# First attention: the order of TensorE's work inside a step (chunk, prior's bands, value product, score, score)

**Profile.** One profiled execution on the slowest core, in us unless ns is written; L12 is line 12 of the kernel. 1 busy time (PEld: TensorE's weight loads), 2 busy tenths in 40 slices (PEclk: granted clock), 3 DMA queues, 4 the chain that ended last, 5 costly groups with the idle time before them and its releaser, 6 DMA issues. The chain is left out here.

```text
span 1087.5 us, 20254 instructions; the slowest of 8 cores (1084.6 to 1087.5 us)
## 1 busy us (share of the span) xinstructions
PE 980.9 (90%) x7618; PEld 559.7 (51%) x7618; DVE 825.4 (76%) x1877; ACT 613.3 (56%) x1061; POOL 315.0 (29%) x295
## 2 busy tenths in 40 slices
PE   4799999999999999999999887889688988897888
PEld 2442232343333333333333575777678866776787
DVE  6884676868877888778772368999877489998884
ACT  3443554746665666666657344777663346776642
POOL 2650030000000000000000146888522058884330
PEclk9995799999999999999999988999899999998999
DMA  7420021101111300111100036454520144535100
GB/s 215 133 80 24 2 48 29 30 4 30 30 30 29 88 24 10 28 29 30 30 7 7 14 86 148 101 131 96 137 66 8 38 102 114 137 92 132 37 15 30
DMA packets 54368, 65.89 MB, mean 61 GB/s; under 512 B 15331, under 2 KB 36030, under 8 KB 54206
## 3 DMA queue, kind: packets, MB, share of 16 engines
q1 hardware_dynamic: 54270, 64.59, 22.9%
HBM read 29.70 MB, written 6.17 MB: 33 GB/s over the span
## 5 line engine op out<-in xcount | busy, mean ns | idle before, releaser
L665 ACT ACTIVATE a_pr<-a_w 128x1024 f32<-128x1024 f32 (+1 forms) x288 | 281.1, 977 | 207.7 <-PE a_w L498 160.0
L785 DVE TENSOR_REDUCE a_mx<-a_b 128x1 f32<-128x512 f32 x335 | 228.2, 690 | 66.0 <-PE a_b L475 64.0
L475 PE MATMUL a_b<-a_kp,a_qp 96*128 96x512 bf16 x550 | 212.9, 399 | 7.7 <-DVE a_bo L924 3.2
L512 PE MATMUL a_po<-a_pr,a_v 128*32 128x288 f32 x2048 | 182.3, 428 | 1.4 <-ACT a_pr L665 1.2
L493 PE MATMUL a_w<-a_qp,a_kp 99*128 99x512 bf16 (+3 forms) x768 | 179.2, 336 | 2.9 <-DMA a_qp<-a_row 2.9
L792 DVE CUSTOM_DVE_ANT_0 a_junk<-a_b,a_gw 128x512 bf16<-128x512 f32 x184 | 127.2, 691 | 40.4 <-PE a_b L475 36.4
L966 POOL CAST a_pk<-a_nm 128x9 bf16<-128x9 f32 x16 | 3.1, 194 | 439.1 <-DVE a_nm L798 421.3
L475 PEld LDWEIGHTS a_b<-a_kp,a_qp 96*128 96x128 bf16 x550 | 50.5, 96 | 142.2 <-issue 115.1
L493 PEld LDWEIGHTS a_w<-a_qp,a_kp 99*128 99x128 bf16 x768 | 71.5, 100 | 66.2 <-issue 17.6
L1722 POOL TENSOR_TENSOR l_p<-l_p,l_rc 128x512 f32<-128x512 f32 (+1 forms) x72 | 99.0, 1400 | 19.5 <-DVE l_rc L1611 19.5
L1475 ACT ACTIVATE l_p<-l_p,l_nm 128x256 f32<-128x256 f32 (+1 forms) x144 | 71.1, 495 | 44.7 <-DVE l_nm L1604 44.5
(11 more groups left out here) (257 smaller groups left out, 1627.6 us busy)
## 6 DMA issues: line engine op xcount, KB each, us to landing
l_keys<-l_queries SPq DMA_DIRECT2D x114, 128.0 KB, 2.4
l_queries<-l_queries SPq DMA_DIRECT2D x76, 128.0 KB, 2.4
k_parts<-raw SPq DMA_DIRECT2D x8, 384.0 KB, 2.6
a_kp<-k_parts SPq DMA_DIRECT2D x16, 192.0 KB, 3.4
raw<-in_wqkv SPq DMA_DIRECT2D x6, 512.0 KB, 4.7
raw<-in_w SPq DMA_DIRECT2D x2, 1408.0 KB, 8.5
l_tab<-in_rotary SPq DMA_DIRECT2D x19, 128.0 KB, 2.4
xk<-in_x SPq DMA_DIRECT2D x4, 512.0 KB, 5.5
```

The source lines that it names most:

```text
L475: eng.matmul(bk, qp[s][0:96, qb * 128:qb * 128 + 128], kp[s][0:96, c * 512:c * 512 + 512], start=True, stop=True).then_inc(full, 1)
L512: m = eng.matmul(po[32 * j:32 * j + 32, 0:NP4], v[:, kb, g, :], pr[:, o:o + NP4], start=kb == 0, stop=kb == NK - 1, skip_group_check=True)
L665: t = eng.activation(pr[:, o:o + w], wide[n % 2][:, 0:w], ACT.Exp, scale=0.25)
L785: t = eng.tensor_reduce(mx[g % 2][:, qb, c:c + 1], banks[i], X, ALU.max)
```

**Starting point.**

- measured time, median: 1100.72 us
- profiled execution: span of the slowest core: 1087.5 us (cores 1084.6 to 1087.5)
- value products, first to last matmul: 89.1 to 605.9 us
- TensorE matmul busy, 240 to 540 us: 60.00, 60.00, 59.98, 60.00, 60.00 of each 60 us, granted clock 1.00
- VectorE busy, the same stretches: 49.02, 47.75, 48.57, 47.76, 48.12 us
- ScalarE busy, the same stretches: 37.05, 36.76, 36.88, 36.85, 37.10 us
- exponentials that waited last for a band matmul, 60 to 560 us: 158 times
- exponentials that waited last for a chunk's own matmul, 60 to 560 us: 67 times

**Reference program.**

```python
# first attention: 4 sequences, L = 2048 tokens, width 256, 16 heads of 16
x = L0_attn_x
h = layernorm(x)
Q, K, V = heads(h @ Wq.T + bq), heads(h @ Wk.T + bk), heads(h @ Wv.T + bv)
scores = Q @ K.T / sqrt(16) + prior_lambda * gaussian_mask(2048)   # the mask is a narrow band around the diagonal
x = x + (softmax(scores) @ V) @ Wo.T + bo
# then layernorm and two layers of local attention and gated feed-forward, which the change leaves alone
```

**Patch.** Both score banks of a step now follow the value product. The other engines' programs, the banks and the waits' counts are the same; VectorE takes the banks in the same order.

```diff
@@ -602,13 +602,10 @@
         for n in range(-LEAD, NS + 3):
             if 0 <= n < NS:
                 chunk(n)
-            banks_now = list(first_pass(n))
-            for what in banks_now[:1]:
-                scores(*what)
             while done < HA * NK and done < blocks_done(max(n, 0)):
                 values_product(done)
                 done += 1
-            for what in banks_now[1:]:
+            for what in first_pass(n):
                 scores(*what)
             if n in units:
                 work[units[n][0]](units[n])
```

**Outcome.** The kernel took 1054.77 us, median of 4 runs (1045.95 to 1062.18), against 1099.99 us of the old order, median of its 4 runs.

A forecast was written before the change was run, and what follows sets the result against it. TensorE was taken to bound the first attention. Fewer switches were to save 25 us and new waits to cost 7 us, middle 18 us, shaded to 13 us: 1088 us, range 1070 to 1103.

The forecast's parts named there:

- the place: First attention, on TensorE's own path: 16 to 34 us, middle 25 us, saved in steps with bands and a value product.
- the saving of a step: In each first-attention step with bands and a value product, fewer column-width switches save between 0.09 and 0.19 us.
- the clock of the first head: First attention: TensorE was read as busy in every stretch from 240 to 540 us at full clock; no clock term was given.
- The switches: Band steps: each way twice, to 32 columns about 0.10 us, back some 0.09 us; one of each goes, or only one.
- the bands' own time: In a band step the bands held 0.18 us for at most 150 columns, some 0.09 us of it read as switching back.
- The number of steps: First attention: about 202 of 288 steps have bands, and 180 of these a value product.
- The new waits: After two steps a head without value product: a stall of 0.1 to 0.35 us, 32 times, taken as 7 us.
- The shading: Middle gain of 18 us cut to 13 us, as the price of bands next to a value product was unseen.
- a fifth and more: First attention, 240 to 540 us: the time VectorE and ScalarE were read to have to spare.

**Why the prediction was wrong.**

The time was forecast at 1088 us, 1070 to 1103, and measured at 1054.77. The direction and the place were right; the gain was forecast at 13 us and was 45. Three terms of the sum failed: the saving of a step was taken too small, the clock of the first head was put at nothing, and the result was shaded down without evidence.

**The main cause.** The bands, small matmuls on 32 columns of weights, used to stand alone between full-width matmuls. Now they run beside the value product, which also works on 32-column parts of the array. They cost little there: a step with four bands fell from 1.88 to 1.64 us, against 1.59 us of a step without any. With the clock effect below taken out, the new order took 1048.81 us and the old 1078.06: 29 us from the steps alone. A run with the score banks apart but the bands still beside the value product kept the gain (0.9596 of before); one with the score banks together and the value product behind them had 0.9952. With all bands left out, the 15 heads behind the first got 43.7 us shorter in the old order and 8.3 us in the new one.

**The switches were priced right, but taken at half, and the bands' own time was left in.** The forecast took 0.10 us for going from full width to 32 columns and 0.09 us for going back, one of them saved for certain and the other perhaps: 0.09 to 0.19 us a step, middle 0.14. The steps saved 0.23 to 0.26 us. In one step with four bands, 1.88 us before and 1.64 us after, 0.10 us went at the score banks, which had a switch to 32 columns between them, and 0.11 us at the bands, which had a switch back behind them: both switches went. Another 0.03 us went at the value product, which ran together with the bands. No run separates the switch back from the bands' own time. Over 176 steps the 0.10 us between 0.14 and 0.24 are some 18 us, less what steps that wait for their exponential lose. The Trainium skill, "TensorEngine Tiling (Array Packing)", section "Key Properties", says that a change of tiling mode drains TensorE and that different tiles can load weights and multiply in parallel. The trace fits both: bands start 0.53 us after the start of their chunk where a score bank starts after 0.43 us, and a value product starts 0.02 us after the bands begin.

**The number of steps was right.** Forecast were 180 steps with bands and a value product; in one head that was read whole there are 11, or 176 in 16 heads. Nine of the 11 gained about 0.24 us each. The other two follow a step without a value product, wait for their exponential, and gained 0.07 and 0.01 us. That head gained 2.25 us; the mean of 15 heads is 1.9, and what the other heads lose was not followed.

**The new waits were sized right.** Forecast were 7 us more of waiting for exponentials; the list of the value product's waits went from 9.5 us in 27 waits to 16.9 in 39, 7.4 us more. With all bands left out it is this side alone that shows: the new order took 1034.49 us and the old 1028.71.

**The clock was missed.** The profile of before showed a mean granted clock of 0.68 from 60 to 120 us, and the forecast counted the steps of the first head like all others. The clock falls at a 2.6 us wait at about 81 us in both orders. In the old order it rose only after the first head's chunks without bands had come, at 118 to 123 us on the eight cores; in the new one at 88 to 94 us. Filling the wait with 14 matmuls that nobody reads brought the old order from 1090.36 to 1078.06 us, 12.3 us. The same filling shortened the first head by 16.0 us in the old order and by 2.2 us in the new one, so of the 15.5 us that the first head won (131.5 to 116.0 us, medians of the eight cores) some 14 us are the clock's. It was this term that took the result out of the range: the steps' 29 us alone would have given some 1071 us, just inside it. The Trainium skill, "TensorE: Matmul & The Clock Gate", section "What's actually happening", says that the throttled state is the default and that activity releases it. The trace agrees that idling is followed by a fall, but shows also almost 40 us of unbroken busy time (83 to 123 us) at the lower clock.

**The shading was unfounded.** The middle of 18 us was cut to 13 us as the price of bands beside a value product was unseen. There was evidence on one side: the value product's own four 32-column matmuls already ran together. One reading was slightly off and changed nothing: VectorE had 18 to 20% of its time to spare, not a fifth and more.

What stays open is why the old order's steps with bands alone don't raise the clock, when they don't lower it either. That the order decides it rests on the profiles: late in both orders with the bands alone, early in the new order, with a score bank inside the chunk, and without bands in either order. It was not tested by a run that changes nothing else, and one core of the run with the value product behind both score banks had its clock back 0.3 us before the last band of the head's first 12 chunks. In one timed run of the new order two cores took 1055.9 and 1058.3 us at a mean clock of 0.948 and 0.947, where the others took 1042.1 to 1048.9 us at 0.965 to 0.976, so the early rise may not be certain in every run.

**What to carry to other kernels.**

Put matmuls that use the same narrow width of the array next to each other, even if they have nothing else in common: two switches of width went, and part of the smaller group's own time with them. When TensorE is the bound, read the cost of a small group from start to start in the timeline (here 0.28 us for four matmuls, where 150 columns at 2.4 GHz are 0.06 us), not from its busy time. Look at the granted clock by windows before counting steps, and after every idle stretch of TensorE: here a single wait of 2.6 us cost 12 us.

**What the runs showed of the hardware.**

- Two bands and the value product behind them started 0.02 us apart; four bands of up to 150 columns, 0.07 to 0.08 us.
- Full width to 32 columns cost 0.10 us, whichever came next, bands or value product: in a step without bands of the new order the value product started 0.53 us after the chunk, where a score bank had followed after 0.43 us.
- After the clock had fallen to 0.50, the old order ran for 34 to 41 us, almost all of it with TensorE busy throughout, before it came back; entered at full clock, the same steps kept it.
